# Softmax denominators of a decoder layer: two running totals a sum, a shared score bank and a fourth maxima bank

### What is the reference?

```python
att = jnp.einsum('bhqd,bhkd->bhqk', q, k) * scale
att = jnp.where(causal[None, None], att, -jnp.inf)
y = jnp.einsum('bhqk,bhkd->bhqd', jax.nn.softmax(att, axis=-1), v)
attc = jnp.einsum('bhqd,bhkd->bhqk', qc, kc) * scale
y = y + jnp.einsum('bhqk,bhkd->bhqd', jax.nn.softmax(attc, axis=-1), vc)
```

### What was edited?

GpSimd and accumulating transfers each keep one running total of a sum, by a plan of letters: `p` and `d` are steps whose exponentials are written straight into the total, `P` is added by GpSimd, `D` by an accumulating DMA that GpSimd issues. A group has 24 GpSimd additions (cut to the live columns) where it had 21 of full width, 7 accumulating transfers of up to 1 MB, and 7 terms on TensorE where it had 17. The bank `ps_den` goes; a term group takes a turn in the ring of three score banks, and the maxima get a fourth bank. The scaling moves from GpSimd to VectorE. `prob` has 7 buffers. What a group's end leaves (terms, copies, reciprocal, scaling, store) runs in the first slots of the next group, and two more bodies of the loop are unrolled.

```diff
-        RING = 3
+        RING, SCORES = 4, 3
-        ps_score = ctx.enter_context(nc.psum_tensor("ps_score", [P, RING, BANK], F32))
+        ps_score = ctx.enter_context(nc.psum_tensor("ps_score", [P, SCORES, BANK], F32))
-        ps_den = ctx.enter_context(nc.psum_tensor("ps_den", [P, BANK], F32))
-        PROBS, ADD_SLOTS = 8, 2
+        PROBS = 7
-        prob_sum = sb("prob_sum", [P, ADD_SLOTS, HG, BANK], F32)
+        pool_sum, dma_sum = ([sb(f"{n}{a}", [P, HG, BANK], F32) for a in range(2)] for n in ("pool_sum", "dma_sum"))
...
+        PLAN = {(0, CROSS): "pdPPDPPDPPDPP", (0, SELF): "pPPP",
+                (1, CROSS): "pdPPDPPDPPDPP", (1, SELF): "pdPPDPPP"}
+            for letters, delay in (("pP", 3), ("dD", 4)):
+                of = tuple(s for s in of_sum if role[s] in letters)
+                if of:
+                    found.append((min(latest, weigh_slot[of[-1]] + (delay if len(of) > 1 else 0)), of))
+            found = [(max(slot for slot, _ in found), of) for _, of in found]
...
+        copy_slot = [weigh_slot[last_step[n]] for n in range(SUMS)]
+        rec_slot = [den_slot[n] + 2 for n in range(SUMS)]
+        scale_slot = [den_slot[n] + 6 for n in range(SUMS)]
+        SLOTS = STEPS
+        LATE = max(scale_slot) + 1 - STEPS
...
+        def item(s, h):
+            return s * HG + h + sum(slot % STEPS < s for slot in den_slot)
+        def den_item(n):
+            return (den_slot[n] % STEPS + 1) * HG + sum(slot % STEPS < den_slot[n] % STEPS for slot in den_slot)
...
             first_maxima()
             body(0, 0, True)
-            with eng.Fori(0, (G - 2) // 2) as i:
+            body(1, 1, True)
+            with eng.Fori(1, G // 2 - 1) as i:
+                body(2 * i, 0, True)
                 body(2 * i + 1, 1, True)
-                body(2 * i + 2, 0, True)
+            body(G - 2, 0, True)
             body(G - 1, 1, False)
+            body(G, 0, False, late=True)
...
+                if role[s] == "P":
+                    j = pool_adds.index(s)
+                    pool.wait_ge(pv_done, g * STEPS + (opening(s) + 1))
+                    if not (isinstance(g, int) and g == 0 and j == 0):
+                        pool.wait_ge(pool_added, g * len(pool_adds) + j)
+                    pool.tensor_tensor(total[0:k, :, f:BANK], total[0:k, :, f:BANK], home(s)[0:k, :, f:BANK], ALU.add)\
+                        .then_inc(pool_added, 1)
                 else:
-                    so_far = total
-                    pool.wait_ge(prob_added, g * ADDS + j)
-                pool.tensor_tensor(total, so_far, prob[:, s % PROBS], ALU.add).then_inc(prob_added, 1)
+                    j, adds = dma_adds[a].index(s), len(dma_adds[a])
+                    pool.wait_ge(pv_done, g * STEPS + (opening(s) + 1))
+                    if not (isinstance(g, int) and g == 0 and j == 0):
+                        pool.wait_ge(dma_added[a], g * (16 * adds) + 16 * j)
+                    pool.sem_inc(dma_begun, 1)
+                    pool.dma_start(total[0:k, :, f:BANK], home(s)[0:k, :, f:BANK], accum_op=ALU.add)\
+                        .then_inc(dma_added[a], 16)
...
+                if i == first_term[n] and not (isinstance(g, int) and g + den_slot[n] // STEPS == G):
+                    wait_bank(pe, g + den_slot[n] // STEPS, den_item(n))
                 for h in range(HG):
-                    last = pe.matmul(ps_den[h * DH:(h + 1) * DH, f:BANK], const.ones[0:k, :], term[0:k, h, f:BANK],
+                    last = pe.matmul(ps_score[h * DH:(h + 1) * DH, den_item(n) % SCORES, f:BANK], const.ones[0:k, :], term[0:k, h, f:BANK],
...
+            def scale(g, n):
+                c, a = n // 2, n % 2
+                dve.wait_ge(rec_loaded[a], g * (16 * HG * QC) + 16 * HG * (c + 1))
+                dve.wait_ge(y_copied, g * SUMS + (n + 1))
+                dve.tensor_tensor(y_raw[a][:, :], y_raw[a][:, :], rec[a][:, :], ALU.mult).then_inc(y_scaled, 1)
+                if a == SELF:
+                    dve.wait_ge(y_scaled, g * SUMS + (n + 1))
+                    if not (isinstance(g, int) and g == 0):
+                        dve.wait_ge(y_stored[c], g * 16)
+                    dve.tensor_tensor(y_out[c][:, :], y_raw[CROSS][:, :], y_raw[SELF][:, :], ALU.add).then_inc(y_sum, 1)
```

More of the change, by code:

```diff
@@ L672, in softmax_attention_stage @@
         score_psum, prob_ready, pv_done = sem("score_psum"), sem("prob_ready"), sem("pv_done")
-        prob_added, den_done = sem("prob_added"), sem("den_done")
+        pool_added, dma_begun, den_done = sem("pool_added"), sem("dma_begun"), sem("den_done")
+        dma_added = [sem(f"dma_added{a}") for a in range(2)]
         y_copied, den_copied = sem("y_copied"), sem("den_copied")
@@ L684, in softmax_attention_stage @@
         TURN_DELAY = 7
-        TERM_STEPS = 4
-        ADD_DELAY = 6
         def maxima(c, a):
@@ L743, in softmax_attention_stage, with opening, home @@
         last_step = [max(s for s in range(STEPS) if sum_of[s] == n) for n in range(SUMS)]
-        def whole(s):
-            c, a, kt, *_ = steps[s]
-            return keys(a, kt) == P and not (a == SELF and kt * P >= c * BANK)
+        weigh_slot = [s + 1 for s in range(STEPS)]
+        PLAN = {(0, CROSS): "pdPPDPPDPPDPP", (0, SELF): "pPPP",
+                (1, CROSS): "pdPPDPPDPPDPP", (1, SELF): "pdPPDPPP"}
+        role = [PLAN[c, a][kt] for c, a, kt, *_ in steps]
+        sums = {"p": pool_sum, "P": pool_sum, "d": dma_sum, "D": dma_sum}
+        pool_adds = [s for s in range(STEPS) if role[s] == "P"]
+        dma_adds = [[s for s in range(STEPS) if role[s] == "D" and sum_of[s] % 2 == a] for a in range(2)]
+        in_ring = [s for s in range(STEPS) if role[s] not in "pd"]
+        def opening(s):
+            return max(i for i in range(s + 1) if role[i] == role[s].lower())
+        def home(s):
+            if role[s] in "pd":
+                return sums[role[s]][sum_of[s] % 2]
+            return prob[:, in_ring.index(s) % PROBS]
         terms = []
         for n in range(SUMS):
[L753 to L758, removed]
+            of_sum = [s for s in range(STEPS) if sum_of[s] == n]
+            latest = min([i for i in range(STEPS) if sum_of[i] == n + 2] + [STEPS + i for i in range(STEPS) if sum_of[i] == n + 2 - SUMS]) - 1
+            found = [(weigh_slot[s], (s,)) for s in of_sum if role[s] == "N"]
+            for letters, delay in (("pP", 3), ("dD", 4)):
[3 more added lines that the diff above has]
+            found = [(max(slot for slot, _ in found), of) for _, of in found]
+            for slot, of in sorted(found):
                 if terms:
@@ L761, in softmax_attention_stage @@
                     slot = max(slot, slot_before + (sum_of[before[0]] != n))
-                terms.append((tuple(of), slot))
-                s += len(of)
+                terms.append((of, slot))
         TERMS = len(terms)
[L765 to L769, removed]
         term_of = {s: i for i, (of, _) in enumerate(terms) for s in of}
@@ L772, in softmax_attention_stage, with due @@
         last_term = [max(i for i in range(TERMS) if sum_of[terms[i][0][0]] == n) for n in range(SUMS)]
[L773 to L780, removed]
+        term_slot = [slot for _, slot in terms]
+        den_slot = [term_slot[i] for i in last_term]
+        copy_slot = [weigh_slot[last_step[n]] for n in range(SUMS)]
[3 more added lines that the diff above has]
+        LATE = max(scale_slot) + 1 - STEPS
+        def due(slots, s, g, late):
+            left = [(i, g - 1) for i, slot in enumerate(slots) if slot == s + STEPS and not (isinstance(g, int) and g == 0)]
+            return left + [(i, g) for i, slot in enumerate(slots) if slot == s and not late]
+        def item(s, h):
+            return s * HG + h + sum(slot % STEPS < s for slot in den_slot)
+        def den_item(n):
+            return (den_slot[n] % STEPS + 1) * HG + sum(slot % STEPS < den_slot[n] % STEPS for slot in den_slot)
+        ITEMS = STEPS * HG + SUMS
+        at = {item(s, h): (s, h) for s in range(STEPS) for h in range(HG)} | {den_item(n): n for n in range(SUMS)}
+        assert len(at) == ITEMS
         def job_cost(j):
             return 200 + j[-1] if j[0] == "max" else 400
-        slot_cost = [(BANK - steps[s][3] if s < STEPS else BANK) + 400 for s in range(SLOTS)]
-        slot_cost[0], slot_cost[1] = 0, slot_cost[1] // 2
+        slot_cost = [BANK - steps[s][3] + 800 + 0 for s in range(SLOTS)]
         REC_COST = 300
[L789 to L793, removed]
         DUE = last_step[SELF] - 1
@@ L798, in spread @@
         def spread(some_jobs, slots):
-            work = sum(job_cost(j) for j in some_jobs) + REC_COST * sum(len(rec_in_slot.get(s, ())) for s in slots)
+            work = sum(job_cost(j) for j in some_jobs) + REC_COST * sum(slot % STEPS in slots for slot in rec_slot)
             return {s: work * slot_cost[s] / sum(slot_cost[i] for i in slots) for s in slots}
@@ L807, in softmax_attention_stage @@
             budget += even[s]
```

(167 more changed lines are left out.)

4 lines of the change are left out of this document (1 added, 3 removed).

### What does the profiler show before the change?

One profiled execution on the slowest core, in us unless ns is written; L12 is line 12 of the kernel. 1 busy time (PEld: TensorE's weight loads), 2 busy tenths in 40 slices (PEclk: granted clock), 3 DMA queues, 4 the chain that ended last, 5 costly groups with the idle time before them and its releaser, 6 DMA issues. The chain is left out here.

```text
span 3549.0 us, 63639 instructions
## 1 busy us (share of the span) xinstructions
PE 3203.9 (90%) x19253; PEld 1267.4 (36%) x19254; DVE 2145.8 (60%) x4127; ACT 1682.7 (47%) x3230; POOL 1860.5 (52%) x698
## 2 busy tenths in 40 slices
PE   6998998999989999999999999999999999777391
PEld 3444444444433333333333333333333333133150
DVE  4433433443457777777677776777777777167246
ACT  4222222222205666566566665656656666545012
POOL 2010010100026878779788787878878878733304
PEclk9999999999979999999999999999999999899695
DMA  5032140230361511221121122123112111053356
GB/s 181 30 136 71 48 157 32 86 126 24 114 186 52 166 46 40 67 67 46 43 72 46 38 69 50 39 65 76 43 41 70 46 37 46 23 194 125 139 174 207
DMA packets 192753, 294.73 MB, mean 83 GB/s; under 512 B 37311, under 2 KB 105841, under 8 KB 190770
## 3 DMA queue, kind: packets, MB, share of 16 engines
q1 hardware_dynamic: 179858, 244.67, 23.5%
q0 software_dynamic: 12576, 45.95, 3.8%
HBM read 174.92 MB, written 114.84 MB: 82 GB/s over the span
## 5 line engine op out<-in xcount | busy, mean ns | idle before, releaser
L1094 ACT ACTIVATE prob<-ps_score 128x512 f32<-128x512 f32 (+4 forms) x2432 | 1195.1, 567 | 640.9 <-PE ps_score L1009 510.6
L1125 DVE TENSOR_REDUCE part_cross<-ps_max 128x1 f32<-128x400 f32 (+1 forms) x2048 | 1040.6, 567 | 305.9 <-PE ps_max L992 301.0
L938 POOL TENSOR_TENSOR prob_sum<-prob_sum,prob 128x2048 f32<-128x2048 f32 x224 | 1014.9, 4531 | 35.5 <-ACT prob L1094 18.7
L992 PE MATMUL ps_max<-ks,qs 96*128 96x400 f16 (+5 forms) x2816 | 952.8, 342 | 18.7 <-DMA qs<-qc_scratch 16.2
L1009 PE MATMUL ps_score<-qs,ks 97*128 97x512 f16 (+4 forms) x2432 | 859.4, 368 | 39.6 <-DMA qs<-max_row 15.5
L1028 PE MATMUL ps_y<-prob,vs 128*32 128x512 f32 (+4 forms) x4864 | 613.4, 577 | 7.8 <-ACT prob L1094 4.2
L938 POOL TENSOR_TENSOR prob_sum<-prob 128x2048 f32<-128x2048 f32 x112 | 508.3, 4539 | 164.6 <-ACT prob L1094 164.6
L992 PEld LDWEIGHTS ps_max<-ks,qs 96*128 96x128 f16 x2816 | 273.0, 97 | 784.6 <-DVE part_cross L1125 412.5
L1125 DVE TENSOR_REDUCE part_self<-ps_max 128x1 f32<-128x512 f32 (+3 forms) x768 | 395.3, 552 | 211.1 <-PE ps_max L995 109.4
L1009 PEld LDWEIGHTS ps_score<-qs,ks 97*128 97x128 f16 (+1 forms) x2432 | 239.0, 99 | 295.0 <-ACT prob L1094 98.7
L603 DVE SCALAR_TENSOR_TENSOR strips<-ps,b_heads,strips 128x512 f16<-128x512 f32 (+1 forms) x160 | 110.2, 703 | 198.0 <-ACT strips L509 197.7
(11 more groups left out here) (242 smaller groups left out, 4017.6 us busy)
## 6 DMA issues: line engine op xcount, KB each, us to landing
ks<-kc_scratch SPq DMA_DIRECT2D x51, 400.2 KB, 5.8
rec<-rec_scratch SPq DMA_DIRECT2D x256, 64.0 KB, 2.1
qs<-qc_scratch SPq DMA_DIRECT2D x102, 128.0 KB, 7.2
vs<-vc_scratch SPq DMA_DIRECT2D x17, 768.0 KB
kc_scratch<-strips SPq DMA_DIRECT2D x32, 400.2 KB, 3.3
vc_scratch<-v_out SPq DMA_DIRECT2D x48, 256.0 KB, 2.3
qs<-q_scratch SPq DMA_DIRECT2D x96, 128.0 KB, 5.1
ks<-k_scratch SPq DMA_DIRECT2D x48, 256.0 KB, 4.9
```

The lines of the kernel that those rows point to most:

```text
L938: pool.tensor_tensor(total, so_far, prob[:, s % PROBS], ALU.add).then_inc(prob_added, 1)
L992: last = pe.matmul(bank[:, 0:n_k], qs[a][p][0:HL, c, h, t * P:(t + 1) * P], ks[a][p][0:HL, h, k0:k0 + n_k], start=True, stop=True)
L1094: act.activation(prob[0:k, s % PROBS, h, f:BANK], ps_score[0:k, n % RING, f:BANK], ACT.Exp, scale=SCALE / WEIGHT ** 2).then_inc(prob_ready, 1)
L1125: dve.tensor_reduce(part[a][:, u, i:i + 1], bank[:, 0:n_k], AX.X, ALU.max).then_inc(max_done, 1)
```

### What were the times without the change?

| what | before |
|---|---|
| time, median of three runs | 3545.65 us |
| the profiled execution: its own time / its span | 3550.68 us / 3549.0 us |
| TensorE busy, whole span | 3203.9 us (90%) |
| VectorE / ScalarE / GpSimd busy | 2145.8 / 1682.7 / 1860.5 us |
| matmuls `ps_den<-prob_sum` from 1500 to 2500 us | 440 records, 56 a group: 7.9 groups, 127 us each |
| `ps_y` matmuls of one whole step, then the next (timeline) | begin at 2047.58 and 2050.41 us: 2.83 us a step |
| `y_raw<-y_raw,rec` on GpSimd | 64 of 1270 ns, 81.3 us |
| GpSimd DMA issue `in_ctx` | 5 of 1060 ns |

### Did it help?

New time over old: 1.056, so slower.

Here the changed kernel takes 3742.15 us against 3544.36 us, both medians of four runs: a ratio of 1.056, 95% interval 1.0541 to 1.0578. It is slower by 5.6% (198 us), where 3450 us was forecast. The profiled execution spans 3743.1 us.

What follows compares the result with a forecast made beforehand. TensorE was taken to bound the softmax stage: 3546 - 120 (terms leaving) - 20 (tails, fourth maxima bank) + 40 (given back) = 3446 us, said as 3450 us, range 3390 to 3570 us.

Steps and rivals of the forecast that it cites:

- TensorE bounds the stage, and ten of seventeen denominator matmul groups leave it: Softmax stage: what leaves TensorE's queue leaves the end; 17 denominator terms a group become 7, so 120 us go.
- 15 to 30 us from the group's tails and a fourth maxima bank: TensorE's idle time at group ends: tails inside the next group and a fourth maxima bank return 15 to 30 us.
- 30 to 50 us given back: Loss allowed for late GpSimd in cross sums, denominators holding a score bank, and VectorE waiting for reciprocals: 30 to 50 us.
- The scaling on VectorE, taken as a wait in its queue for reciprocals: VectorE, in order, waits for reciprocals as GpSimd did, up to 12.5 us at a time; inside the 30 to 50 us.
- GpSimd near 103 us a group, late in a cross sum and catching up: GpSimd's additions and issues near 103 us against a group of about 119; late in cross sums, catching up in self sums.
- The transfers at 6 us for one MB: Software queue: one MB takes 3 us, an accumulating one perhaps double, with 8.5 us between two.
- the strongest way to slower: Accumulating transfers well over 8.5 us block GpSimd; totals late, TensorE waits some 10 us a group: about 3590 us; slower 0.18.
- The wait for reciprocals: VectorE's queue: waits of up to 12.5 us at a time, six slots allowed, counted within the 30 to 50 us.

### Why was the prediction wrong?

**TensorE bounds the stage, and ten of seventeen denominator matmul groups leave it: right.** They cost 242.5 us before and 122.6 us after, the 120 us forecast.

**15 to 30 us from the group's tails and a fourth maxima bank, 30 to 50 us given back: the sum was near, once the failed step is set aside.** With the scaling replaced on VectorE by one-input instructions, at the same slots and behind the same waits, the kernel took 3413.8 us, 133 us under the kernel before, where the sum had 100 us. That kernel does no scaling at all; with the real scaling and hardly any GpSimd additions it was 76 us. The parts were not measured alone.

**The scaling on VectorE, taken as a wait in its queue for reciprocals: this step failed, and it is the main cause of the slowdown.** The prediction put the scaling's move inside its 30 to 50 us, as a wait in front of the moved instructions; what they would take there, beside GpSimd's additions, it put at nothing, without a reason. In this kernel a VectorE instruction with two inputs in SBUF does not run while GpSimd's additions run. `y_raw` took 2704 ns and `y_out` 4589 ns in the mean, where the same instructions took 672 and 692 ns once the additions were cut to 8 columns; that is 320.0 us of VectorE instead of 65.2 us. One traced pair held VectorE for over 8 us; meanwhile no maxima are reduced, and TensorE stops: 43 times and 230.9 us in the 2000 us from 1160. After a stop it starts at the lower level of its clock, 1.2 instead of 2.4 GHz: from 1946 to 1950 us, behind a stop of 6.9 us, the granted clock was 0.50, from 1955 to 1965 us it was 1.00, and the stage's mean fell from 0.99 to 0.91. Replacing the two-input instructions by one-input ones of the same length gave back 328 us, more than the whole loss of 198 us; cutting the additions to 8 columns of one head, with the scaling kept, gave back 272 us; moving the scaling back to GpSimd gave back 209 us. The Trainium skill, in "SBUF — State Buffer", section "Who interferes with whom", says that a VectorE instruction with two SBUF inputs contends with a GpSimd instruction that reads SBUF, while one with a single SBUF input outside the two-port modes does not. By that rule the changed placement was to be distrusted; these traces agree, 4589 against 686 ns beside the same additions.

**GpSimd near 103 us a group, late in a cross sum and catching up: right for the changed kernel, too hopeful for the alternative.** Additions and issues took 1554.9 + 95.1 us, 103 us a group; how late they ran within a cross sum was not measured. After the change TensorE waited 2.7 us for a GpSimd total in 2000 us, and 9.4 us with the one-input instructions on VectorE, where the stage ran 328 us faster. With the scaling back on GpSimd, some 7.6 us a group (64 x 1.27 + 32 x 1.27 us over 16 groups), it waited 81.7 us, and the kernel came to 3533.4 us only, 0.4% under the kernel before. How much of the remaining 120 us to 3413.8 us the late totals are is open: putting the terms two slots later removed that wait and made a longer one, 161.9 us, since the buffers behind the terms came free later, at 3661.0 us.

**The transfers at 6 us for one MB, and as the strongest way to slower: the size was near, the cause was not theirs.** They land after 7.4 us (median), under the 8.5 us between two; TensorE waited for one once, 2.0 us. With all of them cut to 8 columns a head the time stayed at 3749.7 us, and with the transfers whole and the additions cut it was 3469.7 us. The prediction's slower case, 3590 us (10 us of waiting a group against the gain of 7.5), named the wrong cause and was still 150 us short.

**The wait for reciprocals** exists but is small: 15.5 us after the change, 76.3 us with the additions cut, a kernel that took 3469.7 us.

### What carries over to other kernels?

When an instruction moves from one engine to another, price it by its operands and by what the neighbour engine does at that moment, not by its work: in this kernel elementwise instructions with two SBUF inputs were a poor thing to put on VectorE while GpSimd was over 70% busy with SBUF additions of 4.5 us, above all in a queue that feeds TensorE just in time. In a profile look at the mean of a form against its shortest instance (`y_raw`: 679 ns shortest, 5005 ns longest from 1200 to 3000 us); here such a spread was a wait that the busy time hides. And a stop of TensorE cost more than its length, since the clock fell with it.

### What did the runs show of the hardware that was not expected?

- The exclusion is not over after one GpSimd instruction. With each addition cut into four of 1.27 us, a `y_raw` still took up to 5.9 us (median 0.90 us); one traced instance of 5.05 us ended only after the run of four, while the `y_out` behind it took 1.54 us.
- VectorE's wait shows as its busy time: 237 of 300 us busy with 419 instructions after, 220 us with 451 before.
- Not all of VectorE is held up beside GpSimd's additions: 64 reciprocals of 16 columns, one input and the output in SBUF, took 0.230 to 0.253 us in the changed kernel.
- Accumulating transfers of 1 MB, SBUF to SBUF, landed in a median 7.4 us and raised the software queue's share of the 16 transfer engines from 3.8% to 19.1% for 117 MB more. With 116 MB of them taken away again the kernel was no faster, 3749.7 against 3742.2 us.
